# Two-layer kernel on eight cores: rounding add of every second weight unit on ScalarE, and moved x loads, feed-forward steps and z transposes

**Profile.** One profiled execution on the slowest core, in us unless ns is written; L12 is line 12 of the kernel. 1 busy time (PEld: TensorE's weight loads), 2 busy tenths in 40 slices (PEclk: granted clock), 3 DMA queues, 4 the chain that ended last, 5 costly groups with the idle time before them and its releaser, 6 DMA issues.

```text
span 1971.1 us, 28589 instructions; the slowest of 8 cores (1945.2 to 1971.1 us)
## 1 busy us (share of the span) xinstructions
PE 1745.8 (89%) x9920; PEld 886.4 (45%) x9920; DVE 1135.0 (58%) x1553; ACT 813.6 (41%) x1145; POOL 259.7 (13%) x400
## 2 busy tenths in 40 slices
PE   2799999998858999999997997599999999999977
PEld 1354444444323444444443444355665566554433
DVE  4487888888747788888887592011001100126887
ACT  3567677777843333333332352111221122117742
POOL 3000000000000010101102154000000000003445
PEclk9899999999979999999999998799999999999989
DMA  9656787665782444444339789999999999948977
GB/s 219 148 144 190 212 183 162 138 139 120 155 170 55 116 111 99 114 107 116 101 78 248 193 254 210 159 128 193 188 199 195 189 188 199 199 127 276 281 232 237
DMA packets 292455, 333.62 MB, mean 169 GB/s; under 512 B 213456, under 2 KB 230096, under 8 KB 284112
## 3 DMA queue, kind: packets, MB, share of 16 engines
q1 hardware_dynamic: 269728, 221.41, 44.5%
q0 software_dynamic: 22144, 110.21, 28.1%
q10 hardware_dynamic: 432, 0.07, 0.0%
HBM read 285.09 MB, written 71.30 MB: 181 GB/s over the span
## 4 chain that ended last, share of the span: by engine, by line
PE 52%; DMA 14%; DVE 12%; ACT 6%; issue 4%; SPq 4%; DVEq 3%; POOL 2%; another core or an unknown queue 1%; ACTq 0%; POOLq 0%
PE psum L2218 12%; DMA e_ring<-w2p 10%; PE psum L1937 6%; PE psum L590 6%; PE psum L479 5%; PE psum L790 5%; PE psum L818 4%; PE psum L564 3%; PE psum L2191 3%; DVE a_bm L395 2%; PE psum L502 2%; PE psum L2383 2%; SPq L708 2%; DMA a_hqT<-a_qb 2%; ACT a_qb L406 2%
## 5 line engine op out<-in xcount | busy, mean ns | idle before, releaser
L790 PE MATMUL psum<-a_wgu,a_xqT 128*128 128x512 bf16 (+1 forms) x1536 | 313.0, 364 | 23.6 <-DMA a_xqT<-a_qb 17.1
L577 ACT ACTIVATE a_ex<-psum 128x1024 bf16<-128x1024 f32 (+1 forms) x320 | 280.8, 897 | 106.0 <-PE psum L564 52.6
L2228 DVE TENSOR_TENSOR e_ost<-psum,e_b2b 128x512 f32<-128x512 f32 x64 | 43.5, 690 | 461.8 <-PE psum L2218 408.6
L2201 ACT ACTIVATE e_hTe<-psum,e_b1s 128x576 bf16<-128x576 f32 x128 | 94.8, 741 | 419.6 <-PE psum L2191 419.6
L2191 PE MATMUL psum<-e_xTe,e_ring 128*128 128x288 bf16 x2048 | 254.7, 288 | 11.6 <-DMA e_xTe<-xs 11.6
L2218 PE MATMUL psum<-e_ring,e_hTe 128*128 128x512 bf16 x1024 | 228.1, 386 | 41.0 <-DMA e_ring<-w2p 39.4
L790 PEld LDWEIGHTS psum<-a_wgu,a_xqT 128*128 128x128 bf16 x1536 | 150.6, 98 | 184.2 <-issue 30.2
L2191 PEld LDWEIGHTS psum<-e_xTe,e_ring 128*128 128x128 bf16 x2048 | 200.7, 98 | 66.5 <-issue 15.2
L590 PE MATMUL psum<-a_ex,a_vs 128*65 128x512 bf16 (+3 forms) x640 | 176.3, 358 | 20.9 <-ACT a_sT L598 20.8
L479 PE MATMUL psum<-a_xnT,a_wqk 128*128 128x512 bf16 x512 | 149.1, 393 | 45.8 <-DMA a_xnT<-a_xnb 40.7
L818 PE MATMUL psum<-a_wdT,a_hqT 128*128 128x512 bf16 x704 | 161.2, 386 | 28.6 <-DMA a_hqT<-a_qb 28.6
(11 more groups left out here) (182 smaller groups left out, 2095.9 us busy)
## 6 DMA issues: line engine op xcount, KB each, us to landing
e_ring<-w1p POOLq DMA_DIRECT2D x32, 1024.0 KB, 30.7
e_ring<-w2p POOLq DMA_DIRECT2D x32, 1024.0 KB, 24.7
a_row<-wgu SPq DMA_DIRECT2D x44, 512.0 KB, 4.1
os<-e_ost SPq DMA_DIRECT2D x32, 512.0 KB, 4.9
a_row<-wd_flat SPq DMA_DIRECT2D x22, 512.0 KB, 4.7
xs<-a_zero POOLq DMA_DIRECT2D x9, 1024.0 KB, 14.5
a_xt<-x SPq DMA_DIRECT2D x16, 512.0 KB, 7.4
s<-a_so SPq DMA_DIRECT2D x32, 256.0 KB, 2.5
```

Of the source, the lines that this page charges most:

```text
L577: k_ex[n] = done_by(A.activation(pair(ex[n % 3], c, 512, 2, w), pair(pq[2 * (n % 2)], c, 512, 2, w), AF.Exp), p.sed)
L790: inst = T.matmul(pq[b + gu][:, 0:hw], xqT[t % 2][:, j * 128:(j + 1) * 128], wgu[:, o + j * hw:o + (j + 1) * hw], start=(j == 0), stop=(j ...
L2201: k_bank[b] = k_bank[b + 1] = k_h[e] = done_by(A.activation(hTe[:, hc * CAP:(hc + 1) * CAP].rearrange("p (n c) -> p n c", n=2), two_banks( ...
```

**Old kernel.**

| what | value |
|---|---|
| time, median of 3 runs | 2010.64 us (1990.04 to 2018.78) |
| the profiled execution | 1972.63 us, span of its slowest core 1971.1 us |
| busy share of that span | PE 89%, DVE 58%, ACT 41%, POOL 13% |
| 300 to 400 us (attention): busy | PE 92.45, DVE 86.49, ACT 73.59 us |
| 550 to 600 us (attention to feed-forward): busy | PE 30.80, DVE 22.92, ACT 20.16 us; granted clock 0.76 |
| 700 to 800 us (feed-forward): busy | PE 95.20, DVE 85.57, ACT 33.27 us |
| mean granted clock of the slowest core | 0.967 |

**Task.**

```python
# layer 0: xn -> attention s, xn -> FP4 feed-forward g, x + s * g
def fp4_quant_dequant(x):                  # blocks of 16 on the last dimension
    xb = x.reshape(shape[:-1] + (shape[-1] // BLOCK, BLOCK))
    scale = jnp.max(jnp.abs(xb), axis=-1, keepdims=True) / 6.0
    scale = jnp.maximum(scale, jnp.float32(1e-12))
    xn = xb / scale
    idx = jnp.searchsorted(_MID, jnp.abs(xn))
    q = _GRID[idx] * jnp.sign(xn) * scale
    return q.reshape(shape)
def fp4_linear(x, w):
    return jnp.einsum('bsk,nk->bsn', fp4_quant_dequant(x), fp4_quant_dequant(w))
...
xn = _layernorm(x, axis=-1)
s = _L0_attn_ref(xn, ...)                  # causal, 16 heads of 64
gate = fp4_linear(xn, w_gate); y = fp4_linear(xn, w_up)      # 1024 -> 2816
g = _silu(fp4_linear(jax.nn.silu(gate) * y, w_down))         # 2816 -> 1024
x = x + s * g
# layer 1: layernorm, gated linear recurrence, then a mixture of 8 experts (top 2)
```

**Patch.** In `weights()` the units are taken in pairs. The first of a pair has its rounding add done by ScalarE (new `quant_one`), and its mask and scale (`quant_b`) follow on VectorE after the whole of the second unit, which is rounded as before. The pacing constants change with it. At the start, x tiles 4 to 7 are loaded after the transposes of tiles 0 to 3 and tiles 8 to 12 after that of tile 4. In the feed-forward loop `x_first` stands behind `h_second(t - 1, 2)`, the SiLU and gating of slice 1 stand earlier, and in the last iteration one z transpose is issued behind the last transpose of the gated activations.

```diff
--- before.py
+++ after.py
@@ -250,8 +250,6 @@
             load_x(i)
         for t, h in ((identf, "ident"), (bqs, "bq_act"), (bks, "bk_act")):
             k_con = done_by(A.dma_start(out=t[:], in_=dram[h].ap()), p.cst0, 16)
-        for i in range(4, NX):
-            load_x(i)
         k_wqk, k_wv = {}, {}
 
         def load_wqk(hp, free=None):
@@ -322,7 +320,12 @@
             k_xT[i] = done_by(Y.dma_start_transpose(
                 out=xnT[:].rearrange("p (j s) -> p j s", j=ND)[:, :, i * 128:(i + 1) * 128],
                 in_=xnb[i % 4][:]), p.xtr[i % 4], 16)
-            if i + NX < NT:
+            if i < NX - 4:
+                load_x(i + 4)
+            if i + NX < NT and i >= NX - 4:
+                if i == NX - 4:
+                    for j in range(NX, i + NX):
+                        load_x(j)
                 load_x(i + NX)
 
         k_xr, k_xq, k_xin = {}, {}, {}
@@ -422,29 +425,60 @@
         nq = [0]
         k_qfree = {}
 
+        def quant_one(t, q, bmx, k_in, k_qb):
+            b_, r_ = bmx[:], rc[:]
+            after(V, k_in)
+            V.tensor_reduce(b_.rearrange("p (n one) -> p n one", one=1), blocks(t),
+                            axis=AX.X, op=ALU.max, apply_absolute_value=True)
+            V.drain()
+            yield 1.3
+            V.tensor_scalar(b_, b_, 2.0 ** 66 / 6.0, 1e-12 * 2.0 ** 66, ALU.mult, ALU.max)
+            V.drain()
+            V.reciprocal(r_, b_)
+            V.drain()
+            yield 0.9
+            k = done_by(V.scalar_tensor_tensor(blocks(t), blocks(t), 2.0 ** -60, spread(r_),
+                                               ALU.mult, ALU.mult), p.ved)
+            V.drain()
+            yield 1.35
+            hi = t.bitcast(U16).rearrange("p (n two) -> p n two", two=2)[:, :, 1]
+            after(A, k, k_qb, k_kon)
+            return done_by(A.activation(q.bitcast(U16), hi, AF.Identity,
+                                        bias=kon[:, 3:4]), p.sed)
+
+        def unit_out(u, n, k):
+            kind, s, gu, r = UNITS[u]
+            q = qb[n % 3]
+            after(Y, k)
+            if kind == "d":
+                k_qfree[n] = done_by(Y.dma_start(
+                    out=wp_h.ap()[s * 128:(s + 1) * 128, :], in_=q[:]),
+                    p.qbo[n % 3], 16)
+                k_wd.append(k_qfree[n])
+                return
+            h0, hw = SL[s]
+            if s == 3:
+                after(Y, *(k_xT[i] for i in range(NT - 4, NT)))
+            b0 = s * 8192 + gu * ND * hw
+            k_qfree[n] = done_by(Y.dma_start_transpose(
+                out=wgu[:, b0:b0 + ND * hw].rearrange("p (j c) -> p j c", j=ND)
+                [:, :, r * 128:(r + 1) * 128], in_=q[:]), p.qbo[n % 3], 16)
+            k_ws[s].append(k_qfree[n])
+
         def weights():
-            for u, (kind, s, gu, r) in enumerate(UNITS):
+            for u in range(0, NU, 2):
                 n = nq[0]
-                nq[0] += 1
-                q = qb[n % 3]
-                k_rfree[u], k = yield from quant(row[u % 3][:], q[:], 64, k_rl[u],
-                                                 k_qfree.get(n - 3))
+                nq[0] += 2
+                k_rfree[u] = yield from quant_one(row[u % 3][:], qb[n % 3][:], bm2, k_rl[u],
+                                                  k_qfree.get(n - 3))
+                k_rfree[u + 1], k1 = yield from quant(row[(u + 1) % 3][:], qb[(n + 1) % 3][:],
+                                                      64, k_rl[u + 1], k_qfree.get(n - 2))
                 load_row(u + 3)
-                after(Y, k)
-                if kind == "d":
-                    k_qfree[n] = done_by(Y.dma_start(
-                        out=wp_h.ap()[s * 128:(s + 1) * 128, :], in_=q[:]),
-                        p.qbo[n % 3], 16)
-                    k_wd.append(k_qfree[n])
-                else:
-                    h0, hw = SL[s]
-                    if s == 3:
-                        after(Y, *(k_xT[i] for i in range(NT - 4, NT)))
-                    b0 = s * 8192 + gu * ND * hw
-                    k_qfree[n] = done_by(Y.dma_start_transpose(
-                        out=wgu[:, b0:b0 + ND * hw].rearrange("p (j c) -> p j c", j=ND)
-                        [:, :, r * 128:(r + 1) * 128], in_=q[:]), p.qbo[n % 3], 16)
-                    k_ws[s].append(k_qfree[n])
+                k = quant_b(qb[n % 3][:], bm2, 64, k_rfree[u])
+                yield 1.8
+                unit_out(u, n, k)
+                load_row(u + 4)
+                unit_out(u + 1, n + 1, k1)
             norm_x(0)
             n = nq[0]
             nq[0] += 1
@@ -627,12 +661,12 @@
                 in_=o_[:].rearrange("p (c d) -> p c d", c=4)), p.sot[u % 2], 16)
 
         wt = [0.35 + shape(n)[1] / 512 for n in range(NS)]
-        PACE = (1.25, 1.1, 1.08, 1.08, 1.08, 1.08, 0.85, 0.5)
+        PACE = (1.25, 1.1, 1.1, 1.1, 1.1, 1.1, 0.85, 0.4)
         psum_ = sum(wt[n] * PACE[STEPS[n][0]] for n in range(4, NS))
 
         for i in range(4):
             stats(i)
-            if i == 0:
+            if i == 3:
                 scale_bq()
         wgen = weights()
         wleft = [True]
@@ -715,7 +749,7 @@
                     pass
                 tail(pend.pop(0)[0])
             if n >= 4:
-                work(NU * 6.1 * wt[n] * PACE[hp] / psum_)
+                work(NU * 5.7 * wt[n] * PACE[hp] / psum_)
             if last and qt == 3:
                 filler(1e9)
                 if hp + 1 < NP:
@@ -869,10 +903,12 @@
             if end:
                 l1.first_weights(*(k_rfree[NU + t - i] for i in range(3)))
             gated(t, 0)
-            x_first(t + 1)
             if prev:
                 h_second(t - 1, 2)
+            x_first(t + 1)
             gate_up(t, 1)
+            silu(t, 1)
+            gated(t, 1)
             norm_x(t + 2)
             if t >= 3:
                 l1.z_row(t - 3, gg[(t - 3) % 2][:])
@@ -880,8 +916,6 @@
             gate_up(t, 2)
             if end:
                 l1.z_transpose(0, k_gu[t, 1])
-            silu(t, 1)
-            gated(t, 1)
             gate_up(t, 3)
             silu(t, 2)
             h_first(t, 0)
@@ -902,7 +936,6 @@
             h_second(t, 1)
             if end:
                 l1.scale_first(3, None)
-                l1.z_transpose(2)
             if prev:
                 gate_half(t - 1, 0)
             if t >= 2:
@@ -924,6 +957,7 @@
         l1.z_row(l - 2, gg[(l - 2) % 2][:])
         l1.scale_first(4, None)
         h_second(l, 2)
+        l1.z_transpose(2)
         l1.z_transpose(3)
         l1.coefficients(0, l - 1)
         l1.first_chunk({0: k_h[l, 3], 1: k_h[l, 3], 2: k_h[l, 4], 3: k_h[l, 4],
```

**Outcome.** New time over old: 1.0117, so slower.

The changed kernel took 2018.24 us (median of 20 runs), the kernel before 2008.53 us (20 runs); the ratio of the runs that are compared is 1.0117, with a 95% interval of 1.0075 to 1.0159. So the change made the kernel about 23 us slower. The ratio compares only runs in which neither die was slowed at a lower clock, while the medians are over all 20 runs of each, so they lie only 9.7 us apart. The forecast was 16 us faster, and the time lies just above its range.

What follows compares the result with a forecast made beforehand. TensorE was taken as the limit in attention (VectorE close behind) and in the feed-forward. Minus 13, plus 7, minus 7 and minus 3 us gave minus 16 us from 2010.64, rounded to 1994 us, range 1968 to 2018 us.

Steps and rivals of the forecast that it cites:

- 13 us won at the end of attention: End of attention: SyncE's down-projection weight transposes begin 10 to 20 us earlier, removing most of TensorE's 17.1 us wait; minus 13 us.
- 7 us lost by ScalarE's adds: Attention: 33 adds, 38 us, join the exponentials' queue; most fits idle time, a fifth or so reaches TensorE; plus 7 us.
- 7 us won at the start: Kernel start: an x load holds SyncE's queue 9.25 us between first transposes; half the loads go ahead of them; minus 7 us.
- 3 us won at the end of the feed-forward: Feed-forward end: the last activation transpose took 7.38 us; without a z transpose ahead of it, minus 3 us.
- the feed-forward is bound by TensorE and its reordering gives nothing: Feed-forward loop: TensorE sets the time, so the new order gains nothing until the stage's end.
- way to the slow side: ScalarE's adds wait for a late VectorE, delaying exponentials and TensorE: 1.2 us per add, end gains halved, about 2030 us.

**Why the prediction was wrong.**

The prediction said 1994 us, 16 us faster (2010.64 less 16 is nearer 1995), as a sum of four terms: 13 us won at the end of attention, 7 us lost by ScalarE's adds, 7 us won at the start, 3 us won at the end of the feed-forward, and nothing from the new feed-forward order. The measured ratio was 1.0117 (1.0075 to 1.0159), about 23 us slower. The stage means of the eight cores tell where: the feed-forward started at 601.5 us instead of 582.4 us, and took 496.3 us instead of 476.0 us.

**The main cause, and the step that failed first: "the feed-forward is bound by TensorE and its reordering gives nothing".** It cost more than any other part. With the new feed-forward order alone, put into the kernel before, the stage took 496.9 us against 476.0 us. With only the SiLU and the gating of slice 1 moved ahead, and the two rounding steps left in their old order, it took 471.3 us, less than before. So with the early SiLU in place the swap of `x_first` and `h_second` costs 25.6 us (496.9 - 471.3), some 1.7 us in each of the 15 tiles that have both; the swap without the early SiLU was not run. The mechanism is seen in the changed kernel. VectorE scales the row of the next tile, ScalarE must add to it, and behind that add in ScalarE's queue stands the SiLU that VectorE's next instruction needs:

```profile
799.48 1.23 DVE L405 SCALAR_TENSOR_TENSOR a_row<-a_row,a_rc 128x1024 f32<-128x1024 f32 x1
802.59 0.69 DVE L843 TENSOR_TENSOR a_hh<-a_hh,psum 128x512 f32<-128x512 f32 x1 [1.88 <-ACT a_hh L836]
```

```profile
800.86 1.15 ACT L409 ACTIVATE a_qb<-a_row,a_kon 128x1024 uint16<-128x1024 uint16 x1 [4.67 <-DVE a_row L405]
801.91 0.58 ACT L836 ACTIVATE a_hh<-psum 128x512 f32<-128x512 f32 x1
```

VectorE idles 1.88 us, just while ScalarE adds (1.15 us) and computes the SiLU (0.58 us). With `h_second` left between the two, that time is filled and 0.58 us of idle time stay. The Trainium skill, "PSUM — Partial Sum Buffer", section "Engine vs sequencer instructions", says that the queues of ScalarE and VectorE are strict first in, first out. The trace agrees: the add waits 4.67 us for VectorE at the head of ScalarE's queue, and the SiLU starts only behind it.

The reason why the prediction missed it is how it read the page of the kernel before: TensorE 95.20 of 100 us busy, VectorE 85.57. The rest of VectorE's time was not free. From 700 to 940 us it was busy 204.1 us, waited 17.5 us for ScalarE (9.9 us for adds, 7.6 us for SiLUs), and most of what is left are gaps of about 0.07 us between its 279 instructions, which don't count as busy. TensorE in turn waited only for what VectorE had rounded. The waits of that stretch (in total, times, longest) in the kernel before, then in the changed one:

```profile
DVE a_hh L809 <- ACT a_hh L802: 7.6, 8, 1.0
PE psum L818 <- DMA a_hqT<-a_qb: 12.8, 8, 2.1
```

```profile
DVE a_hh L843 <- ACT a_hh L836: 15.1, 8, 1.9
PE psum L824 <- DVE a_hh L843: 17.0, 7, 3.0
```

So VectorE's round through a tile was about as long as TensorE's. With the change its waits for ScalarE from 700 to 940 us, eight tiles, grew from 17.5 to 28.8 us, 1.4 us a tile, and over all 16 tiles the stage grew by 1.3 us a tile. In the tile shown it was 32.3 us from one scaling of a row to the next (799.48 to 831.78 us) against 30.1 us in one of the kernel before (802.25 to 832.39 us). TensorE now waits 17.0 us for the gating, a wait that the kernel before doesn't have. The Trainium skill, "Perfetto Trace Analysis", section "Identifying the Most-Contended Engine", warns that the busy share of matmuls is no good measure of how close a kernel is to its limit. The traces agree: from 700 to 940 us the kernel before shows TensorE 227 us busy with 1109 matmuls, the changed one 223 us busy with 1077, and the one with the early gating alone still finds room for 1130 at 230 us.

**Second: 13 us won at the end of attention, because less rounding is left for the last head pair.** Nothing of that came. SyncE's transposes of the down-projection weights were to begin 10 to 20 us earlier; on the slowest core they began 25.0 us later (546.38 against 521.34 us), since attention itself had become longer. The prediction had also misread where they began: it has them start only behind a weight transpose at 527.65 us, and the first had been issued before it. The last projection started at 533.5 us instead of 514.6 us, and from there to the first gate/up matmul it took 68.0 us against 67.8 us. The wait for the first activations in front of the feed-forward shrank on the slowest core from 17.1 to 14.0 us, not by 13 us. The pace table, in which the prediction saw the gain, is worth 1.2 us, no more than the scatter: with the old table the paired kernel started the feed-forward at 598.9 us, with the new one at 600.1 us.

**Third: the pairing was given no price of its own.** The pairing with its adds on ScalarE, put alone into the kernel before, starts the feed-forward 17.7 us later. With the rounding add of the first unit of each pair left out, it still starts 9.7 us later. Of that, 5.6 us (mean of the cores; 6.8 us on the core looked at) are lost at one place, at 278 to 299 us: on that core VectorE waits 4.96 us for a unit's buffer to be carried out and TensorE then 3.91 us for VectorE. In pairs both outputs are issued together behind the second unit, and the load of a row stands behind the transpose of the first. In the same stretch the kernel before, with one unit at a time, has no wait of TensorE over 0.8 us. That the later issue is the reason, rather than only the place where it shows, was not tried by itself. The place isn't fixed either: with the old pace table nothing was lost there, and the feed-forward still started 16.5 us later. The rest of the 9.7 us wasn't traced to a wait, and the factor in `work()` that the change also lowers was not tried alone. So why pairs cost 9.7 us without the adds stays open in part.

**Fourth: 7 us lost by ScalarE's adds.** The size was right at the start of the feed-forward and the reason was not, so the size was luck. Leaving the adds out brings 8.0 us back (600.1 to 592.1 us). The prediction took this for 38 us of work that mostly fits into idle time, and it does: with the add two pieces later in the program, where VectorE has passed, 6.8 us of the 8.0 us are gone, and what the same 33 adds still cost, 1.2 us, is within the scatter. What costs is ScalarE's wait for VectorE, 12.5 us in all on the slowest core of the changed kernel, in front of the exponentials and accumulator copies. The prediction named that wait as its way to the slow side, with 1.2 us at each add, 40 us in all. It exists, but it is worth 7 us. (By its own terms that way adds up to about 2039 us, and not to the 2030 us that it gave: 40 us lost, and 11.5 us, half of 23 us, won.)

**Fifth: 7 us won at the start.** TensorE did start its first projection 8.7 us earlier (28.2 against 36.9 us), but with the start alone changed the feed-forward began only 1.4 us earlier (581.0 against 582.4 us), and the time was not measurably different (ratio 1.0036, 0.9981 to 1.0091). The second quarter of the projections needs the tiles that are now loaded later. On the core looked at it started at 54.27 us instead of 53.41 us, with a wait of 12.92 us instead of 5.30 us in front of it; an early start in front of a wait is no gain.

**Sixth: 3 us won at the end of the feed-forward.** From the last gate/up matmul to the last down matmul it took 30.7 us instead of 34.6 us, so this term came about as forecast. The new order alone, with the z transposes where they were, had 33.1 us, so 2.4 us at most are the z transpose's.

The parts, each put alone into the kernel before, nearly add up: 17.7 us later by the pairing, 1.4 us earlier by the start and 20.9 us in the feed-forward, with the 3.9 us that the changed kernel gets back behind it, make 33.3 us, and the changed kernel is 35.4 us later at the last down matmul (1128.4 against 1093.0 us). In the mean span of the eight cores over the timed runs compared, the order alone adds 13.5 us, the pairing 10.0 us and the start 3.4 us (each uncertain by some 4 us, the last not clear of nothing), 26.9 us together; the changed kernel has 30 to 32 us more. The slowest core's time shows less of it, about 23 us, and none of the three parts alone is clear of no change in it (ratios 1.0046, 0.9968 and 1.0036): the slowest core lay on average 20 to 23 us above the mean of its run in the kernel before, 18.1 us in the changed kernel and 12.3 us with the pairing alone. Why it lies closer to the mean there stays open. That the order is the main cause rests on the stage times and the mean spans, where it is the largest part, with the pairing not far behind.

**What to carry to other kernels.**

When two engines hand work to and fro, look at what each does between its hand-over and the result that it needs back: an instruction that fills this gap is worth its place, and moving it away costs the gap once in each iteration. Before calling a stage bound by TensorE, compare the period of its loop with the round of the second engine, with the gaps between its instructions and its waits for a third one; where the two are level, an order that lengthens either lengthens the loop. Work moved to an engine with idle time was nearly free here only where it could start when it got there: put it behind a margin, so that it doesn't wait at the head of the queue.

**What the runs showed of the hardware.**

SyncE's sequencer held the transpose of a 128x1024 unit for 1.22 us at most places. Between 273 and 295 us it held it for 2.93 to 6.68 us in the paired kernel without adds, and for up to 4.22 us in the kernel before. The paired kernel without adds moved 291 GB/s from 280 to 300 us, with 130 GB/s in the 40 us before that; the kernel before 300 and 131 GB/s. A unit's output and the row load behind it are late together there, since both go through this one queue: the row load is issued at 290.29 us, when the transpose of 283.55 us has been held for its 6.68 us.

From 120 to 500 us the granted clock of TensorE was 0.99 to 1.00 of full speed on all cores of the kernel before, and 0.98 to 0.99 in the changed one, with stretches at half of full speed (0.5, the lower of its two levels) scattered over attention. Where TensorE stopped, the clock was lower too: from 280 to 300 us it was busy 13.53 us at a granted clock of 0.89 in the paired kernel without adds, and 17.62 us at 1.00 in the kernel before. In the feed-forward, from 700 to 940 us, the granted clock was 0.98 with the new order and 1.00 with the early gating alone.
